# Order of the attention stage's DMA copies: quads loaded by kind, and whole quads or tiles behind a shift

## The chip, the cores and the metric

The kernel runs on one core of one Trainium2 chip. The metric is the device time of one execution in microseconds (us); the median of several runs is compared.

## The reference

The input is a float32 array of 2 batches of 512 positions of 512 features. The block is a half-weighted feed-forward, a causal attention with ALiBi bias, and the same feed-forward again:

```python
x = x + 0.5 * ffn(layernorm(x), ln_w, gate_w, up_w, down_w)   # RMS norm, silu(g) * u, inner size 1792
x = x + attention(layernorm(x), w_qkv, q_ln_w, q_ln_b, k_ln_w, k_ln_b, w_out)
x = x + 0.5 * ffn(layernorm(x), ln_w, gate_w, up_w, down_w)

# attention: 32 heads of 16 features
qkv = clip(x @ w_qkv.T, -8, 8)
q, k = layer_norm(q) * q_ln_w + q_ln_b, layer_norm(k) * k_ln_w + k_ln_b
scores = q @ k.T / 4 + slope[head] * (key - query)             # masked where key > query
y = softmax(scores) @ v @ w_out.T
```

## The kernel before

Every float32 product is made of three products of values split into a high and a low part. The kernel goes through the first feed-forward, the q, k and v products, the attention and the second feed-forward; TensorE, VectorE, ScalarE, GpSimd and SyncE each run an order of their own, written out by hand, with semaphores between them. All DMA copies are issued by SyncE, in one order and one queue.

**What the attention reads.** The normalised q and k are split and left in the tile `staged`, one row tile of 128 positions at a time, in four kinds (high and low parts of q and k). `write_staged(t, parts)` writes row tile t to the array `stacks` in HBM, one copy of 256 KB for each kind, so that heads come to lie on rows: tiles 0 to 3 are batch 0, tiles 4 to 7 batch 1. A *quad* is the data of eight heads. `load_quad(Q, e)` reads it back into `ring[Q % 4]`, a buffer of two operand sides a (0 for queries, 1 for keys); head e = 0 lies on partitions 0 to 63 and e = 1 on partitions 64 to 127. For each e there are four copies: of 16 rows (128 KB), 32 rows (256 KB), 32 rows and 16 rows, so a quad is eight copies and 1.57 MB. `load_constant(p, e)` puts the rows of the ALiBi bias into ring p, two copies of 32 and 48 KB for each e.

**Groups and steps.** A group G is four heads of a quad (two groups to a quad, 16 groups). TensorE goes through 18 steps s, with 5 units i in each. In step s it makes the first scores of group s (`first_scores`, L1238, and `mask_first`, L1262), from which VectorE takes row maxima (`take_max`, L977 and L980); the maxima are turned (L1295), taken to `m_t` by ScalarE (`take_shift`, L744) and copied by SyncE as two more rows into the ring: this is the *shift* of a group, `load_shift(G)`, four copies of 4 KB, issued in step G + 1. In step G + 2 TensorE makes the second scores with the shift in them (`mask_second`, L1262, which waits for `shift_loaded`, and `second_scores`, L1248), ScalarE the exponentials (L736) and TensorE the product with v (`probs_v`, L1312). Groups 2Q and 2Q + 1 read quad Q, so quad Q must be in its ring by step 2Q.

**SyncE's order in the attention.** `attention_loads()` first issues the constants of rings 0 and 1, `write_staged` of tiles 0 to 3, quads 0 and 1, and `write_staged(4)`. Then, for s from 1 to 16, it issues `load_shift(s - 1)`, which waits for `m_taken`, and behind it what the tables say for s: `LATE_CONSTANTS` (the constants of rings 2 and 3, at 1 and 3), `HALVES_AT` (halves e of quads) and `WRITES_AT` (tiles 5 to 7). `load_quad` waits for `qk_done` (quads 2 and 3, since rings 2 and 3 lie where the weights of q and k were), for `b_filled` (later quads: the second scores of the ring's last groups), and for `written` of all four tiles of the batch. TensorE waits for `quad_loaded` at the first unit of a group's first scores.

Of the kernel before, what the change touches and what calls it, by code (L numbers as in the profile page):

```python
# [24 lines left out]
F32 = mybir.dt.float32  # L25
# [7 lines left out]
HD = D // H  # L33
KC = D // P
TILES = B * S // P
# [18 lines left out]
RINGS = 4  # L54
ROWS = 64
# [59 lines left out]
def slot_of(c):  # L115
# [5 lines left out]
STEPS = range(NG + 2)  # L121
WO_AT = {9: 0, 10: 1}
GU_AT = {14: 0, 15: 1}
LATE_CONSTANTS = {1: 2, 3: 3}
HALVES_AT = {1: ((2, 0),), 2: ((2, 1),), 3: ((3, 0),), 4: ((3, 1),), 6: ((4, 0), (4, 1)), 7: ((5, 0),), 8: ((5, 1),),
             9: ((6, 0),), 10: ((6, 1),), 11: ((7, 0),), 12: ((7, 1),)}
WRITES_AT = {1: ((5, (0, 1)),), 2: ((5, (2, 3)),), 3: ((6, (0, 1)),), 4: ((6, (2, 3)),), 5: ((7, range(4)),)}
TURNS_AT = {(NG, 3): 0, (NG, 4): 1, (NG + 1, 1): 2, (NG + 1, 2): 3}
LOWS_AT = {(NG, 4): 0, (NG + 1, 1): 1, (NG + 1, 2): 2, (NG + 1, 3): 3}
V_FIRST = 4  # L130
# [35 lines left out]
def quad_of(G):  # L166

    return G // 2


def phys_of(Q):

    return Q % RINGS
# [7 lines left out]
def block_of(G, j):  # L181

    return 2 * (G % 2) + j
# [7 lines left out]
def build(nc, x_in, w_gu, w_down, w_qkv, w_out, ln_w, qk_norm, con, out):  # L191
    persistent = ExitStack()
    with persistent:
        def sem(name):
            return persistent.enter_context(nc.semaphore(name))
# [3 lines left out]
        def at(offset, name, shape, dt=F32):  # L199
            return nc.alloc_sbuf_tensor_at(name, shape, dt, offset=offset)  # L200
# [51 lines left out]
        ring = [at(offset, f"ring{p}", [P, 2, QT, KC, P], F32R) for p, offset in enumerate((88960, 105344, 163776, 180160))]  # L252
# [24 lines left out]
        stacks = nc.dram_tensor("stacks", (B, 2, 8, 2 * HD, KC * S), F32R, kind="Internal").ap()  # L277
# [35 lines left out]
        qk_done = sem("qk_done")  # L313
# [11 lines left out]
        quad_loaded = [sem(f"quad_loaded{p}") for p in range(RINGS)]  # L325
# [33 lines left out]
        def updates_before(f):  # L359

            return f * (FFN_UPDATES + ATT_UPDATES)
# [19 lines left out]
        def piece_source(p):  # L381
            kind, _, c = p
            if kind == "gu":
                return w_gu[c], PIECE
            if kind == "wd":
                return w_down[c], D
            return {"qk": w_qkv[c], "v": w_qkv[4 + c % 2], "wo": w_out[c % 2]}[kind], PIECE
# [16 lines left out]
        @block.sync  # L404
        def _(sp):
            def load_piece(n):

                sp.wait_ge(piece_lo, n - RAW + 1)
                source, size = piece_source(pieces[n])
                sp.dma_start(raw[:, n % RAW, 0:size], source).then_inc(raw_loaded[n % RAW], 16)  # L410

            def write_staged(t, parts=range(4)):

                b, s = t // QT, t % QT
                sp.wait_ge(z_staged, 2 * (t + 1))
                for kind in parts:
                    a, row = ((0, 0), (0, HD), (1, HD), (1, 0))[kind]
                    sp.dma_start(stacks[b, a, :, row:row + HD, 512 * s:512 * s + 512].bitcast(F32),
                                 staged[:, s, kind].rearrange("p k n -> p (k n)").bitcast(F32)).then_inc(written[s], 16)

            def load_constant(p, e):

                for a, n in ((0, 4), (1, CON_ROWS - 4)):
                    rows = slice(ROWS * e + 3 * HD, ROWS * e + 3 * HD + n)
                    sp.dma_start(ring[p][rows, a].rearrange("p t k n -> p (t k n)").bitcast(F32),
                                 con_rows[2 * p + e, 4 * a:4 * a + n].bitcast(F32)).then_inc(quad_loaded[p], 16)

            def load_quad(Q, e):

                b, i, p = Q // 4, Q % 4, phys_of(Q)  # L430
                if Q in (2, 3):
                    sp.wait_ge(qk_done, 2 * TILES)
                elif Q >= RINGS:
                    sp.wait_ge(b_filled, NU * (2 * (Q - RINGS) + 2))
                for s in range(QT):
                    sp.wait_ge(written[s], WRITES * (b + 1))
                for a, to, row, n in ((0, 0, 0, HD), (0, HD, 0, 2 * HD), (1, 0, 0, 2 * HD), (1, 2 * HD, HD, HD)):
                    rows = slice(ROWS * e + to, ROWS * e + to + n)
                    sp.dma_start(ring[p][rows, a].rearrange("p t k n -> p (t k n)").bitcast(F32),
                                 stacks[b, a, 2 * i + e, row:row + n].bitcast(F32)).then_inc(quad_loaded[p], 16)  # L440
            def load_shift(G):

                p = phys_of(quad_of(G))
                sp.wait_ge(m_taken, G + 1)
                for e in range(2):
                    rows = slice(ROWS * e + SCORED, ROWS * e + SHIFTED)
                    for j in range(2):
                        first = HD * e + 8 * j
                        sp.dma_start(ring[p][rows, 0, :, block_of(G, j), :].bitcast(F32),
                                     m_t[first:first + 8, G % 2, :].bitcast(F32)).then_inc(shift_loaded[G % 2], 16)  # L450

            def attention_loads():

                sp.wait_ge(x_updated, FFN_UPDATES)
                sp.wait_ge(con_saved, 16)
                for p in range(2):
                    load_constant(p, 0)
                    load_constant(p, 1)
                for t in range(QT):
                    write_staged(t)  # L460
                for Q in range(2):
                    for e in range(2):
                        load_quad(Q, e)
                write_staged(QT)
                for s in range(1, NG + 1):
                    load_shift(s - 1)
                    if s in LATE_CONSTANTS:
                        load_constant(LATE_CONSTANTS[s], 0)
                        load_constant(LATE_CONSTANTS[s], 1)
                    for Q, e in HALVES_AT.get(s, ()):  # L470
                        load_quad(Q, e)
                    for t, parts in WRITES_AT.get(s, ()):
                        write_staged(t, parts)
                    if s == 11:
                        load_piece(piece_no["gu", 1, 1])
                        load_piece(piece_no["wd", 1, 0])

            for t in range(TILES):
                sp.dma_start(x[:, t, :], x_in[t * P:(t + 1) * P, :]).then_inc(x_loaded[t], 16)
                if t == 0:  # L480
                    sp.dma_start(lnw_row[:, :], ln_w.broadcast_to([P, D])).then_inc(lnw_loaded, 16)
                if 1 <= t <= RAW:
                    source, n = piece_source(pieces[t - 1])
                    sp.dma_start(raw[:, t - 1, 0:n], source).then_inc(raw_loaded[t - 1], 16)
            sp.dma_start(con_rows.bitcast(F32), con).then_inc(con_saved, 16)
            sp.dma_start(wb[:, :, :], qk_norm).then_inc(wb_loaded, 16)
            for n, p in enumerate(pieces):
                if n < RAW or p == ("wd", 1, 0):
                    continue
                if p == ("gu", 1, 1):  # L490
                    attention_loads()
                else:
                    load_piece(n)
            base = updates_before(1) + TILES
            for t in range(TILES):

                sp.wait_ge(x_updated, base + t + 1)
                sp.dma_start(out[t * P:(t + 1) * P, :], x[:, t, :]).then_inc(stored, 16)
            sp.wait_ge(stored, 16 * TILES)
# [960 lines left out]
```

## Time and profile before

| | |
|---|---|
| median of 3 runs | 759.23 us (757.16 to 760.82) |
| the profiled execution | 756.44 us, span 754.6 us |
| TensorE busy | 721.9 us, 96% |
| ScalarE, VectorE, GpSimd busy | 221.8, 308.1, 268.6 us |
| DMA | 53.93 MB, 26.0% of the 16 engines' span |
| attention steps 1 to 16 | from about 330 to 490 us of the span |

The page of the profile gives for each engine the busy time, then the chain of work that ended last, followed back from the last instruction. Times of the trace are us from the span's start. A timeline row has start, duration, engine, line, operation, tiles, count, and in brackets the idle time of the engine before it with what ended it. SPq is SyncE's sequencer, whose rows are DMA issues. PEclk is the granted share of TensorE's clock.

### The profile page before, as it was taken

The numbers are of one execution on the slowest core, as the hardware profiler recorded it, in microseconds if no ns is written. First come the engines' busy times: TensorE is split into PE (matmuls) and PEld (weight loads), VectorE is DVE, ScalarE is ACT, GpSimd is POOL, SyncE is SP. The second block draws the span as 40 slices with busy tenths as digits, with TensorE's granted clock in tenths as the row PEclk, the third lists the DMA queues.
The fourth block names the chain that finished last, engine by engine and source line by source line (L and its number), as shares of the span: only waits on it lengthen the run. The fifth ranks groups of instructions, "written<-read, shape, count | busy, mean of one in ns | idle before, by whom it ended". The sixth has DMA issues, their size and how long they took to land.

```text
span 754.6 us, 10821 instructions
## 1 busy us (share of the span) xinstructions
PE 721.9 (96%) x4346; PEld 547.3 (73%) x4346; DVE 308.1 (41%) x507; ACT 221.8 (29%) x360; POOL 268.6 (36%) x244
## 2 busy tenths in 40 slices
PE   3999999999999999997899999989999999999998
PEld 1788888888888888863455565567888888888886
DVE  6521211122135576475787876737222111212111
ACT  4412210021201156614555644664121200111200
POOL 4666640056447266600041010104654510266400
PEclk9999999999999999997999999999999999999999
DMA  7122110012112215856765450010312200031011
GB/s 258 43 83 83 56 58 15 1 64 62 59 61 104 74 29 163 165 119 125 142 141 97 101 114 2 8 39 1 100 54 84 70 14 1 1 111 43 1 56 56
DMA packets 19602, 53.93 MB, mean 71 GB/s; under 512 B 2944, under 2 KB 3456, under 8 KB 17920
## 3 DMA queue, kind: packets, MB, share of 16 engines
q1 hardware_dynamic: 19552, 53.23, 26.0%
q8 instruction: 35, 0.57, 0.3%
q14 instruction: 15, 0.12, 0.1%
HBM read 42.48 MB, written 11.14 MB: 71 GB/s over the span
## 4 chain that ended last, share of the span: by engine, by line
PE 86%; DVE 4%; DMA 3%; ACT 3%; issue 2%; SPq 1%; POOL 1%; ACTq 0%; DVEq 0%
PE ps L1073 23%; PE ps L1075 23%; PE ps L1074 23%; PE ps L1312 4%; DMA ring<-m_t 2%; PE ps L1262 2%; ACT probs L736 2%; PE ps L1238 2%; DVE row_max L980 2%; PE ps L1248 1%; PE ps L1349 1%; PE ps L1325 1%; PE ps L1356 1%; DMA x<-x_in 1%; PE ps L1350 1%
## 5 line engine op out<-in xcount | busy, mean ns | idle before, releaser
L1073 PE MATMUL ps<-xt_hi,gu_hi 128*128 128x512 f32 x448 | 177.3, 396 | 0.2 <-issue 0.2
L1075 PE MATMUL ps<-xt_lo,gu_hi 128*128 128x512 f32 x448 | 176.6, 394 | 0.0
L1074 PE MATMUL ps<-xt_hi,gu_lo 128*128 128x512 f32 x448 | 176.0, 393 | 0.0
L582 POOL TENSOR_TENSOR act_lo<-act_f,act_hi 128x512 fp32r<-128x512 f32 x56 | 72.6, 1296 | 182.3 <-ACT act_hi L684 181.6
L903 DVE TENSOR_TENSOR act_f<-ps,silu_g 128x512 f32<-128x512 f32 x56 | 38.8, 692 | 229.4 <-PE ps L1075 136.9
L674 ACT ACTIVATE silu_g<-ps 128x512 f32<-128x512 f32 x56 | 33.6, 599 | 304.9 <-PE ps L1075 304.9
L736 ACT ACTIVATE probs<-ps 128x1024 f32<-128x1024 f32 x80 | 80.4, 1024 | 65.9 <-PE ps L1248 65.9
L1073 PEld LDWEIGHTS ps<-xt_hi,gu_hi 128*128 128x128 f32 x448 | 84.2, 188 | 19.9 <-issue 1.3
L1074 PEld LDWEIGHTS ps<-xt_hi,gu_lo 128*128 128x128 f32 x448 | 84.2, 188 | 19.3
L1075 PEld LDWEIGHTS ps<-xt_lo,gu_hi 128*128 128x128 f32 x448 | 84.2, 188 | 19.2
L980 DVE TENSOR_REDUCE row_max<-ps 128x2 f32<-128x768 f32 (+1 forms) x96 | 79.1, 865 | 30.3 <-PE ps L1262 30.2
L1073 PE MATMUL ps<-wd_hi,act_hi 128*128 128x512 f32 x224 | 88.4, 395 | 0.0
L1075 PE MATMUL ps<-wd_lo,act_hi 128*128 128x512 f32 x224 | 88.0, 393 | 0.0
L1074 PE MATMUL ps<-wd_hi,act_lo 128*128 128x512 f32 x224 | 87.9, 392 | 0.0
L558 POOL TENSOR_TENSOR gu_lo<-raw,gu_hi 128x1024 fp32r<-128x1024 f32 x28 | 69.4, 2479 | 41.5 <-DVE gu_hi L863 39.0
L892 DVE SCALAR_TENSOR_TENSOR x<-ps,x 128x512 f32<-128x512 f32 x40 | 27.6, 691 | 126.8 <-PE ps L1075 118.3
L1075 PEld LDWEIGHTS ps<-wd_lo,act_hi 128*128 128x128 f32 x224 | 42.1, 188 | 9.6
L1074 PEld LDWEIGHTS ps<-wd_hi,act_lo 128*128 128x128 f32 x224 | 42.1, 188 | 9.4
L1073 PEld LDWEIGHTS ps<-wd_hi,act_hi 128*128 128x128 f32 x224 | 42.1, 188 | 9.3
L1312 PE MATMUL ps<-probs,vext 128*17 128x256 f32 (+3 forms) x512 | 45.5, 453 | 2.4 <-ACT probs L736 2.4
L1238 PE MATMUL ps<-ring 52*128 52x512 f32 (+3 forms) x256 | 37.1, 349 | 4.2 <-ACT probs L736 3.5
L558 POOL TENSOR_TENSOR wd_lo<-raw,wd_hi 128x512 fp32r<-128x512 f32 x28 | 36.4, 1303 | 8.9 <-ACT wd_hi L658 6.0
(105 smaller groups left out, 860.1 us busy)
## 6 DMA issues: line engine op xcount, KB each, us to landing
raw<-w_gu SPq DMA_DIRECT2D x28, 512.0 KB, 3.2
stacks<-staged SPq DMA_DIRECT2D x32, 256.0 KB
ring<-stacks SPq DMA_DIRECT2D x32, 256.0 KB
raw<-w_down SPq DMA_DIRECT2D x28, 256.0 KB, 2.6
ring<-stacks SPq DMA_DIRECT2D x32, 128.0 KB
raw<-w_qkv SPq DMA_DIRECT2D x6, 512.0 KB, 3.2
x<-x_in SPq DMA_DIRECT2D x8, 256.0 KB, 7.5
out<-x SPq DMA_DIRECT2D x8, 256.0 KB, 2.0
```

The lines of the kernel that those rows point to most:

```text
L558: nc.gpsimd.tensor_tensor(lo, v, hi.bitcast(F32), ALU.subtract).then_inc(piece_lo, 1)
L582: nc.gpsimd.tensor_tensor(act_los[f][:, slot_of(c), at], act_fs[f][:, n % 2, :], act_his[f][:, slot_of(c), at].bitcast(F32), ALU.subtract) ...
L674: nc.scalar.activation(silu_gs[f][:, n % 2, :], ps[:, 2 * (n % 2), :], ACT.Silu).then_inc(silu_done, 1)
L736: nc.scalar.activation(probs[:, idx % PROBS, 0:2 * w].rearrange("p (e n) -> p e n", e=2), ps[:, bank:bank + 2, 0:w], ACT.Exp).then_inc(exp ...
L892: nc.vector.scalar_tensor_tensor(out=x[:, t, :], in0=ps[:, bank, :], scalar=scale, in1=x[:, t, :], op0=ALU.mult, op1=ALU.add).then_inc(x_u ...
L903: nc.vector.tensor_tensor(act_fs[f][:, n % 2, :], ps[:, 2 * (n % 2) + 1, :], silu_gs[f][:, n % 2, :], ALU.mult).then_inc(act_f_ready, 1)
L980: last = nc.vector.tensor_reduce(row_max[:, G % 2, :, j, qt], ps[:, bank:bank + 2, col:col + w], mybir.AxisListType.X, ALU.max)
L1073: nc.tensor.matmul(dst, w[0], v[0], start=first, stop=False)
L1074: nc.tensor.matmul(dst, w[1], v[0], start=False, stop=False)
L1075: return nc.tensor.matmul(dst, w[0], v[1], start=False, stop=last)
L1238: nc.tensor.matmul(ps[:, bank + e, col:col + w].rearrange("p (t n) -> p t n", n=P), ring[p][rows, 0, qt, block_of(G, j), :], ring[p][rows, ...
L1312: last = nc.tensor.matmul(ps[32 * s:32 * s + VW, PV, kc * P:S], vext[:, b, kc, head_of(G, e, j), :], probs[:, (NU * G + i) % PROBS, e * wi ...
```

## The change

- `load_quad(Q, e)` becomes `load_quad(Q, a)`: it loads one operand side of a quad, and its four copies alternate between e = 0 and e = 1.
- `HALVES_AT` puts both sides of a quad in one step: quads 2 to 7 at 1, 3, 6, 8, 10, 12.
- `WRITES_AT` puts all four kinds of a tile in one step: tiles 5, 6, 7 at 2, 4, 5.
- The constants of rings 2 and 3 are issued ahead of the loop, behind `write_staged(4)`, with a wait for `qk_done`; `LATE_CONSTANTS` goes.

```diff
-LATE_CONSTANTS = {1: 2, 3: 3}
-HALVES_AT = {1: ((2, 0),), 2: ((2, 1),), 3: ((3, 0),), 4: ((3, 1),), 6: ((4, 0), (4, 1)), 7: ((5, 0),), 8: ((5, 1),),
-             9: ((6, 0),), 10: ((6, 1),), 11: ((7, 0),), 12: ((7, 1),)}
-WRITES_AT = {1: ((5, (0, 1)),), 2: ((5, (2, 3)),), 3: ((6, (0, 1)),), 4: ((6, (2, 3)),), 5: ((7, range(4)),)}
+HALVES_AT = {1: ((2, 0), (2, 1)), 3: ((3, 0), (3, 1)), 6: ((4, 0), (4, 1)), 8: ((5, 0), (5, 1)), 10: ((6, 0), (6, 1)),
+             12: ((7, 0), (7, 1))}
+WRITES_AT = {2: ((5, range(4)),), 4: ((6, range(4)),), 5: ((7, range(4)),)}
...
             def load_constant(p, e):
 
+                if p >= 2:
+                    sp.wait_ge(qk_done, 2 * TILES)
                 for a, n in ((0, 4), (1, CON_ROWS - 4)):
...
-            def load_quad(Q, e):
+            def load_quad(Q, a):
...
-                for a, to, row, n in ((0, 0, 0, HD), (0, HD, 0, 2 * HD), (1, 0, 0, 2 * HD), (1, 2 * HD, HD, HD)):
-                    rows = slice(ROWS * e + to, ROWS * e + to + n)
-                    sp.dma_start(ring[p][rows, a].rearrange("p t k n -> p (t k n)").bitcast(F32),
-                                 stacks[b, a, 2 * i + e, row:row + n].bitcast(F32)).then_inc(quad_loaded[p], 16)
+                for to, row, n in (((0, 0, HD), (HD, 0, 2 * HD)), ((0, 0, 2 * HD), (2 * HD, HD, HD)))[a]:
+                    for e in range(2):
+                        rows = slice(ROWS * e + to, ROWS * e + to + n)
+                        sp.dma_start(ring[p][rows, a].rearrange("p t k n -> p (t k n)").bitcast(F32),
+                                     stacks[b, a, 2 * i + e, row:row + n].bitcast(F32)).then_inc(quad_loaded[p], 16)
...
                 for Q in range(2):
-                    for e in range(2):
-                        load_quad(Q, e)
+                    for a in range(2):
+                        load_quad(Q, a)
                 write_staged(QT)
+                for p in range(2, RINGS):
+                    load_constant(p, 0)
+                    load_constant(p, 1)
                 for s in range(1, NG + 1):
                     load_shift(s - 1)
-                    if s in LATE_CONSTANTS:
-                        load_constant(LATE_CONSTANTS[s], 0)
-                        load_constant(LATE_CONSTANTS[s], 1)
-                    for Q, e in HALVES_AT.get(s, ()):
-                        load_quad(Q, e)
+                    for Q, a in HALVES_AT.get(s, ()):
+                        load_quad(Q, a)
```

## Rows read from the trace of the kernel before

**Rows 1.** The page: the chain that ended last, its shares by line.
```profile
PE ps L1073 23%; PE ps L1075 23%; PE ps L1074 23%; PE ps L1312 4%; DMA ring<-m_t 2%; PE ps L1262 2%; ACT probs L736 2%; PE ps L1238 2%; DVE row_max L980 2%; PE ps L1248 1%; PE ps L1349 1%; PE ps L1325 1%; PE ps L1356 1%; DMA x<-x_in 1%; PE ps L1350 1%
```

**Rows 2.** Timeline of TensorE: the first instructions of steps 2 to 8.
```profile
336.63 0.26 PE L1262 MATMUL ps<-before_half,ident_half 64*128 64x64 bf16 x4
...
350.40 0.26 PE L1262 MATMUL ps<-before_half,ident_half 64*128 64x64 bf16 x4 [2.76 <-DMA ring<-m_t]
...
361.69 0.26 PE L1262 MATMUL ps<-before_half,ident_half 64*128 64x64 bf16 x4
...
372.48 0.26 PE L1262 MATMUL ps<-before_half,ident_half 64*128 64x64 bf16 x4 [2.17 <-DMA ring<-m_t]
...
381.08 0.26 PE L1262 MATMUL ps<-before_half,ident_half 64*128 64x64 bf16 x4
...
389.65 0.26 PE L1262 MATMUL ps<-before_half,ident_half 64*128 64x64 bf16 x4
...
400.57 0.26 PE L1262 MATMUL ps<-before_half,ident_half 64*128 64x64 bf16 x4 [1.21 <-DMA ring<-m_t]
```

**Rows 3.** Chain in order of time (start, us, what): shifts 1, 3 and 6.
```profile
342.69 7.66 DMA ring<-m_t
...
366.92 5.51 DMA ring<-m_t
...
394.94 5.59 DMA ring<-m_t
```

**Rows 4.** Timeline of SyncE's DMA issues.
```profile
313.46 2.44 SPq L418 DMA_DIRECT2D stacks<-staged  x4
332.07 2.67 SPq L449 DMA_DIRECT2D ring<-m_t  x4
334.79 1.44 SPq L425 DMA_DIRECT2D ring<-con_rows  x4
...
384.26 2.66 SPq L449 DMA_DIRECT2D ring<-m_t  x4
387.60 3.56 SPq L439 DMA_DIRECT2D ring<-stacks  x8
...
438.57 2.59 SPq L449 DMA_DIRECT2D ring<-m_t  x4
...
450.67 2.59 SPq L449 DMA_DIRECT2D ring<-m_t  x4
```

**Rows 5.** SyncE's waits: line, what ended them, us in total, times, longest.
```profile
SPq L449 <- ACT m_t L744: 93.9, 16, 16.2
```

**Rows 6.** Stretches: us, busy of PE, PEld, DVE, ACT, POOL, PEclk, DMA share, GB/s.
```profile
344.00:347.60 3.60, 3.35 (x52) 1.97 (x48) 2.22 (x4) 1.94 (x2) 0.00 (x0) 1.00 1.00 251
347.60:350.40 2.80, 0.04 (x5) 0.01 (x2) 0.67 (x3) 0.00 (x0) 0.00 (x0) 1.00 0.73 118
350.80:357.70 6.90, 6.90 (x53) 2.88 (x49) 3.74 (x4) 3.92 (x5) 0.00 (x0) 0.51 0.27 84
...
372.50:376.00 3.50, 3.44 (x47) 2.26 (x49) 2.41 (x2) 2.93 (x5) 0.00 (x0) 1.00 0.48 101
```

**Rows 7.** Stretches of the DMA alone: constants, quads 0 and 1, tile 4's writes.
```profile
256.50:263.00 6.50, 6.50 (x34) 5.43 (x33) 2.75 (x7) 1.20 (x2) 0.94 (x2) 1.00 0.25 53
308.00:310.00 2.00, 2.00 (x13) 1.65 (x12) 1.21 (x2) 1.10 (x3) 1.92 (x3) 1.00 0.98 197
311.00:313.00 2.00, 2.00 (x13) 1.65 (x12) 0.49 (x1) 1.37 (x4) 1.10 (x2) 1.00 0.90 131
...
306.50:324.90 18.40, 18.40 (x99) 14.29 (x98) 9.33 (x13) 8.54 (x20) 7.87 (x8) 1.00 1.02 171
325.00:330.70 5.70, 5.70 (x40) 4.04 (x40) 3.77 (x7) 0.00 (x0) 0.00 (x0) 1.00 0.50 181
```

**Rows 8.** Timeline of VectorE and TensorE around shift 0.
```profile
337.83 0.50 PE L1238 MATMUL ps<-ring 52*128 52x512 f32 x2 [0.65 <-DVE row_max L980]
...
339.60 1.22 DVE L980 TENSOR_REDUCE row_max<-ps 128x2 f32<-128x1024 f32 x1
```

## The prediction

> **What bounds the kernel now.** I read the page's chain first [rows 1]: most of it is TensorE in the two feed-forward stages (L1073 to L1075), which the change does not touch. What the change touches stands in the chain as "DMA ring<-m_t", 2%: the shift. In step s TensorE starts with the second scores of group s-2, and these wait for the four small copies of load_shift(s-2), which SyncE issued in the step before. The timeline of TensorE at the step starts [rows 2] gives the period. Undisturbed steps take 8.60 and 8.57 us (372.48 to 381.08, 381.08 to 389.65). Four are longer: 13.77 us (to 350.40, of it 2.76 idle for shift 1), 11.29 us (350.40 to 361.69), 10.79 us (2.17 idle for shift 3) and 10.92 us (1.21 idle for shift 6). The chain [rows 3] shows why: after its last issue shift 1 needs 7.66 us, shift 3 5.51 us and shift 6 5.59 us.
>
> SyncE's timeline [rows 4] shows what lay ahead of these three in the one queue: ahead of shift 1 four constant copies, half a quad and half a tile of pieces (from 334.79 on), ahead of shift 3 the same kinds, ahead of shift 6 a whole quad (eight issues from 387.60, 3.56 us). SyncE is not late itself: it waited 93.9 us in 16 waits for the shift's data [rows 5], so it has room in every step. The shift is late because its few packets stand behind data in the queue. The 11.29 us step has another reason. Between 350.8 and 357.7 TensorE's granted clock was 0.51, the lower of its two levels (1.2 GHz), with TensorE busy throughout [rows 6]; just before, from 347.6 to 350.4, it had been busy for 0.04 us. The idle 2.2 us ahead of 372.5 were followed by a granted clock of 1.00 [rows 6]. So the stall for shift 1 costs twice, the other two only themselves.
>
> **The change part by part.** Bytes, copies and instructions stay the same (64 quad copies, 32 writes, 16 constant copies); places in SyncE's queue change. The data ahead of each shift becomes: shift 1: quad 2 whole; shift 2: tile 5 whole; shift 3: quad 3 whole; shift 4: tile 6 whole; shift 5: tile 7, as now; shift 6: quad 4, as now; shifts 8, 10 and 12: quads 5, 6 and 7 whole; shifts 7, 9 and 11: nothing. Each of the last six has half a quad ahead now, and none of them made TensorE wait. A whole tile is no danger: shift 5 has one ahead now, and its step starts on time at 389.65 [rows 2].
>
> What a whole quad does, shift 6 shows: from the quad's first issue (387.60) to the shift's release (394.94 + 5.59 = 400.53) 12.93 us [rows 3, 4]. If T is the start of one shift's issue, the quad behind it starts at T + 2.7 (four issues, 2.66 us [rows 4]), so the next shift arrives at T + 15.6. It is wanted at T + 13.9 to 14.0: a shift's issue starts 3.18 us after its step (384.26 against 381.08), and the step that wants the next shift starts two periods of 8.57 us after that step. So a whole quad as it moves now makes a shift 1.7 us late.
>
> **Relief** is the part that no row shows. The copies of a quad now alternate between partitions 0 to 63 and 64 to 127, and nothing follows in the queue behind shifts 6, 8 and 10 where now a half quad does. Lower bound 0: where the present order passes from one half to the other, two 16-row copies (262 KB) meet, and 311 to 313 shows 131 GB/s, so they went one behind the other; 32-row copies gave 197 [rows 7]. Upper bound: the two first quads (3.15 MB) fill 306.5 to 324.9, 9.2 us each [rows 7], and the fastest mixed traffic, 251 GB/s between 344 and 347.6 [rows 6], would need 6.3 us: 2.9 us. I take 1.0, near the lower end, because the boundary row is of the same copies in the same queue. Were the order wrong for the memory, relief could also be negative (last rival).
>
> The Trainium skill speaks against any: "DMA: Bandwidth & Descriptors", section "Rules for kernel authors", says of two transfers to disjoint partition halves not to bother, since they serialize on the same engines. The 131 GB/s agree. By that rule relief is what the empty queue behind the shift gives, and the sum is that of the second rival below.
>
> With relief 1.0 the terms are:
> - Shift 1: the constants no longer stand between shift 0 and the quad, so quad 2 starts issuing at 334.8. Plus 12.93, minus 1.0, is 346.7; I add 1.0 because the constants may still be moving on some engines (below): 347.7. It is wanted at 350.40 - 2.76 = 347.64. Gain 2.76 - 0.1 = 2.7 (without relief 1.7).
> - The clock: with that idle gone, step 350.40 to 361.69 should take 8.57: gain 2.7 (0 if the clock falls all the same).
> - Shift 3: 0.7 late instead of 2.17: gain 1.5 (0.5 to 2.2).
> - Shift 6: its quad starts later, since SyncE waits for tile 7's writes (387.60 against 386.92, the end of shift 5's issues); it is wanted at 400.57 - 1.21 = 399.36 and comes at 399.5: gain 1.0 (0 to 1.2).
> - Shifts 8 and 10: 0.7 late each where none is now: loss 1.4 (0 to 3.4). Shift 12 has room, since with a projection in the step the shifts come 12.1 us apart (438.57 to 450.67 [rows 4]).
> - The constants of rings 2 and 3: eight issues at once behind write_staged(4), whose own end at 315.90, with SyncE then idle to 332.07 [rows 4]; their new wait for qk_done is long met, since TensorE was at v_product by then, and only shift 0 is queued behind it. But their packets stand ahead of shift 0. The tile's writes keep the queues busy to 330.7 [rows 7], and eight such copies alone took from 256.5 to 263.0 [rows 7]. That puts shift 0 at about 337.4, wanted at 336.63. VectorE hides it: the next scores, which TensorE makes behind the second scores from 337.83 to about 338.4, are taken by VectorE only at 339.60 [rows 8], so about 1 us is free. Without that cover it costs 0.8; I take a loss of 0.3 (0 to 1.7).
>
> The quads themselves: each is wanted by first_scores right behind the second scores that want the shift, and lands ahead of that shift in the queue, so it makes no wait of its own. Waits of load_quad for b_filled and written are met as now, as a quad is never loaded earlier than its first half was, apart from its second half.
>
> **The sum:** 2.7 + 2.7 + 1.5 + 1.0 - 1.4 - 0.3 = 6.2 us. The profiled execution took 756.44 us (span 754.6, 1.8 around it): it becomes 750.2. It lies 2.8 below the median of the runs, 759.23, so the median becomes 753.0. What is late next is the step itself, the alternation of ScalarE's exponentials and TensorE at 8.57 us, so no more than the excess of the four steps can be had.
>
> **The rivals.**
> 1. Halves move side by side. If a quad takes 7.5 us or less instead of 9.2, all shifts are on time: 2.76 + 2.72 + 2.17 + 1.21 = 8.9, median 750.3. For it: the mixed traffic's 251 GB/s, by which the queue can move a quad that fast; against it: the 131 GB/s at the boundary.
> 2. The stalls are handed on. With relief 0, shifts 1, 3, 6, 8, 10 are late by 1.1, 1.7, 1.2, 1.7, 1.7: the gains are 1.7 + 2.7 + 0.5, the losses 3.4 + 0.3: 1.2 us, median 758.0; and 760.7 if the clock falls all the same. This is the case in which the alternation does not do what it says.
> 3. Slower: the new order makes a quad take longer, because a shorter run of copies to each half leaves the engines to wait for one another at seven changes of half in a quad instead of one. Five shifts then wait behind it, so 1 us more per quad costs 5 us: 759.2 - 1.2 + 5d. From d = 0.24 us on nothing is gained, from 1.0 us (a ninth of a quad) it is more than 0.5% slower; at 1.8 us, and with the clock falling again, 769.7. For it: 16-row copies are slow already; against it: at the one change that the rows show, the rate stayed that of 16 rows.
>
> **How the numbers follow.** Forecast 753.0: 0.46. Rival 1: 0.20. Rival 2: 0.22. Rival 3: 0.12. A change of 0.5%, 3.8 us, is about what a measurement of this kernel can tell from none. The forecast's own spread (the clock term alone is 2.7) puts 0.04 of it inside that bound: faster 0.62, within 0.5% 0.26, slower 0.12. The range goes from rival 1 less the runs' own spread of 1.6 to rival 2 without the clock term: 748.7 to 760.7.
>
> **What would show it.** Right: the step that ended at 350.40 ends near 347.7 without a long idle stretch, the lower clock between 350 and 358 is gone, the idle of shift 3 is under 1 us, and steps 10 and 12 show a short new idle for the shift. Relief is read directly: from the first issue of quads 3, 5 and 6 to the release of the shift behind, 11.9 us instead of 12.93. Wrong: 12.9 or more there; a TensorE wait of over 1 us at the start of step 2 for shift 0; or a lower clock in the same place.

## The result and the profile after

The changed kernel takes 746.92 us (median of 6 runs, 745.80 to 748.08) against 759.32 us (6 runs, 756.61 to 761.26): ratio 0.9839, 95% interval 0.9814 to 0.9864, 12.4 us faster. It lies below the range of the prediction. A repetition on another chip gave 746.90 against 759.75, ratio 0.983 (0.9785 to 0.9875).

| | before | after |
|---|---|---|
| median | 759.32 us | 746.92 us |
| profiled execution, span | 756.44, 754.6 us | 746.30, 744.4 us |
| TensorE's waits for the shift | 2.76, 2.17, 1.21 us | none |
| steps 2, 3, 4, 7 | 13.77, 11.29, 10.79, 10.92 us | 9.55, 8.55, 8.56, 9.62 us |

The page of the changed kernel, the chain that ended last by line:

```profile
PE ps L1075 24%; PE ps L1077 24%; PE ps L1076 24%; PE ps L1314 4%; PE ps L1264 2%; ACT probs L738 2%; PE ps L1240 2%; DVE row_max L982 2%; PE ps L1250 2%; PE ps L1095 1%; PE ps L1327 1%; PE ps L1351 1%; PE ps L1358 1%; PE ps L1352 1%; PE ps L1164 1%
```

"DMA ring<-m_t", 2% in [rows 1], is no longer among the largest. TensorE's timeline at the starts of steps 2 to 12, as in [rows 2]:

```profile
336.88 0.26 PE L1264 MATMUL ps<-before_half,ident_half 64*128 64x64 bf16 x4
...
346.43 0.26 PE L1264 MATMUL ps<-before_half,ident_half 64*128 64x64 bf16 x4
...
354.98 0.26 PE L1264 MATMUL ps<-before_half,ident_half 64*128 64x64 bf16 x4
...
363.54 0.26 PE L1264 MATMUL ps<-before_half,ident_half 64*128 64x64 bf16 x4
...
380.65 0.26 PE L1264 MATMUL ps<-before_half,ident_half 64*128 64x64 bf16 x4
...
390.27 0.26 PE L1264 MATMUL ps<-before_half,ident_half 64*128 64x64 bf16 x4
...
407.40 0.26 PE L1264 MATMUL ps<-before_half,ident_half 64*128 64x64 bf16 x4
...
425.25 0.26 PE L1264 MATMUL ps<-before_half,ident_half 64*128 64x64 bf16 x4
```

No row has an idle time in brackets: shift 1 (346.43), shift 3 (363.54), shift 6 (390.27), shift 8 (407.40) and shift 10 (425.25) are all there when wanted. The last one only just: the chain that ended last shows it released at 421.15 + 4.06 = 425.21.

```profile
421.15 4.06 DMA ring<-m_t
```

SyncE's timeline, for the arrival times below, as in [rows 4]:

```profile
316.25 4.24 SPq L426 DMA_DIRECT2D ring<-con_rows  x8
332.31 2.68 SPq L451 DMA_DIRECT2D ring<-m_t  x4
335.17 3.56 SPq L441 DMA_DIRECT2D ring<-stacks  x8
...
349.61 2.63 SPq L451 DMA_DIRECT2D ring<-m_t  x4
352.41 3.56 SPq L441 DMA_DIRECT2D ring<-stacks  x8
...
396.18 3.56 SPq L441 DMA_DIRECT2D ring<-stacks  x8
...
413.35 4.84 SPq L441 DMA_DIRECT2D ring<-stacks  x8
```

From a quad's first issue to the step that wants the shift behind it (which did not wait) are 346.43 - 335.17 = 11.3, 363.54 - 352.41 = 11.1 and 407.40 - 396.18 = 11.2 us, where quad 4 to shift 6 took 12.93 before [rows 3, 4]; the arrivals lie at or below these times. Quad 6 to shift 10, the one arrival that the chain gives, took 425.21 - 413.35 = 11.9 us: its eight issues were spread over 4.84 us, and two copies of weights were issued behind the shift. Stretches (columns as in [rows 6]), of the two first quads and of steps 2 and 3:

```profile
306.90:315.00 8.10, 8.10 (x41) 6.64 (x40) 4.13 (x7) 6.07 (x15) 5.14 (x6) 1.00 1.06 207
...
307.00:323.40 16.40, 16.40 (x91) 12.78 (x89) 7.34 (x11) 8.55 (x20) 7.61 (x8) 1.00 1.01 193
...
336.90:346.40 9.50, 7.36 (x97) 4.11 (x97) 8.65 (x13) 5.16 (x6) 0.00 (x0) 1.00 0.85 159
346.40:355.00 8.60, 8.31 (x115) 4.65 (x113) 6.61 (x12) 5.45 (x7) 0.00 (x0) 1.00 0.55 153
```

The two quads move at 193 GB/s, where 18.40 us at 171 GB/s stood in [rows 7]: 8.2 us for a quad instead of 9.2. The granted clock stays at 1.00 (2.4 GHz) in both steps; the stretch of 0.51 in [rows 6] is gone.

### The profile page after: what moved, and what is told of

Its sections match the earlier page's. It is cut to its first block, busy times and chain, and to the rows that moved or that the text cites. A ratio compares the mean times of both kernels' runs of the same rounds, so it can differ in the third digit from the quotient of the medians.

```text
span 744.4 us, 10821 instructions
## 1 busy us (share of the span) xinstructions
PE 718.4 (97%) x4346; PEld 546.2 (73%) x4346; DVE 309.7 (42%) x507; ACT 221.6 (30%) x360; POOL 268.9 (36%) x244
## 4 chain that ended last, share of the span: by engine, by line
PE 89%; DVE 4%; ACT 3%; DMA 1%; issue 1%; POOL 1%; SPq 0%; ACTq 0%; DVEq 0%
PE ps L1075 24%; PE ps L1077 24%; PE ps L1076 24%; PE ps L1314 4%; PE ps L1264 2%; ACT probs L738 2%; PE ps L1240 2%; DVE row_max L982 2%; PE ps L1250 2%; PE ps L1095 1%; PE ps L1327 1%; PE ps L1351 1%; PE ps L1358 1%; PE ps L1352 1%; PE ps L1164 1%
## 5 line engine op out<-in xcount | busy, mean ns | idle before, releaser
L1314 PE MATMUL ps<-probs,vext 128*17 128x256 f32 (+3 forms) x512 | 43.7, 437 | 2.4 <-ACT probs L738 2.4
L541 POOL TENSOR_SCALAR rstd<-mean_var 128x1 f32<-128x1 f32 x24 | 12.4, 515 | 77.4 <-DVE mean_var L826 77.0
```

Of the source, the lines that this page charges most:

```text
L1314: last = nc.tensor.matmul(ps[32 * s:32 * s + VW, PV, kc * P:S], vext[:, b, kc, head_of(G, e, j), :], probs[:, (NU * G + i) % PROBS, e * wi ...
```

## The experiments

Four things had to be told apart: the early constants, the alternation of the halves, the tables (whole quads and tiles), and the clock.

**The alternation undone.** In the changed kernel, the copies of a quad go half by half again (lines left out are marked):

```diff
-            def load_quad(Q, a):
+            def load_quad(Q, e):
...
-                for to, row, n in (((0, 0, HD), (HD, 0, 2 * HD)), ((0, 0, 2 * HD), (2 * HD, HD, HD)))[a]:
-                    for e in range(2):
...
+                for a, to, row, n in ((0, 0, 0, HD), (0, HD, 0, 2 * HD), (1, 0, 0, 2 * HD), (1, 2 * HD, HD, HD)):
...
```

> The changed kernel's tables and early constants, but the eight copies of a quad go half by half again (four to partitions 0 to 63, then four to 64 to 127). Theory (half the relief is the alternation, half is that no quad follows behind the shift): from a quad's first issue to the release of the shift behind it 11.9 us instead of the 10.9 of the changed kernel; shifts 1, 3, 8 and 10 come some 0.4 to 1.0 us late each, median 749 to 750. Rival (the alternation does nothing, copies to the two halves go one behind the other in any order; the empty queue did it all): 10.9 us, no waits, median 747. Rival (the alternation did it all): 12.9 us, five stalls of 1 to 2 us, median 753 to 756.

Measured: 750.87 us, ratio 0.991 (0.9881 to 0.9939). TensorE's step starts that waited, with that of step 8, which did not (393.53), and of SyncE the rows of quads 4 and 5:

```profile
338.66 0.26 PE L1263 MATMUL ps<-before_half,ident_half 64*128 64x64 bf16 x4 [1.59 <-DMA ring<-m_t]
...
366.71 0.26 PE L1263 MATMUL ps<-before_half,ident_half 64*128 64x64 bf16 x4 [0.66 <-DMA ring<-m_t]
...
393.53 0.26 PE L1263 MATMUL ps<-before_half,ident_half 64*128 64x64 bf16 x4
...
411.34 0.26 PE L1263 MATMUL ps<-before_half,ident_half 64*128 64x64 bf16 x4 [0.62 <-DMA ring<-m_t]
...
430.46 0.26 PE L1263 MATMUL ps<-before_half,ident_half 64*128 64x64 bf16 x4 [1.33 <-DMA ring<-m_t]
```
```profile
381.73 3.57 SPq L440 DMA_DIRECT2D ring<-stacks  x8
...
399.43 3.56 SPq L440 DMA_DIRECT2D ring<-stacks  x8
```

Quad 5 to shift 8 takes 411.34 - 399.43 = 11.9 us, with nothing queued behind that shift; with the alternation it is at most 11.2. Quad 4 to shift 6, with nothing behind, takes at most 393.53 - 381.73 = 11.8 us, where the same quad and shift took 12.93 before, with half a quad behind. So the relief has two parts: about 1.0 for the half quad that is gone from behind the shift, and at least 0.7 for the alternation. Not every copy behind a shift costs this: shift 3 of this run, with the four writes of tile 6 behind it, came 366.71 - 354.85 = 11.9 us after its quad's first issue. The theory held, but for one thing that it did not have: the first wait, 1.59 us, is for shift 0. Without the alternation quads 0 and 1 end later, and the early constants behind them come to stand in front of shift 0; the run with the constants alone, below, shows the same wait, 0.97 us, where the kernel before had none.

**The alternation alone.** The kernel before, with only the changed `load_quad(Q, a)`; tables and constants as before.

> The kernel before with one thing changed: quads are loaded by operand side with the copies alternating between the halves of the partitions; tables and constants as before. Theory (the alternation is half the relief): quad 4 to shift 6 12.0 us instead of 12.93, TensorE's three waits for the shift 1.8, 1.3 and 0.3 us instead of 2.76, 2.17 and 1.21, median 755 to 757. Rival (alternation does nothing): 12.9 us and 759. Rival (alternation did it all): shift 6 without a wait, median 751 or less.

Measured: 753.16 us, ratio 0.9948 (0.9915 to 0.998).

```profile
348.56 0.26 PE L1263 MATMUL ps<-before_half,ident_half 64*128 64x64 bf16 x4 [2.26 <-DMA ring<-m_t]
...
395.07 0.26 PE L1263 MATMUL ps<-before_half,ident_half 64*128 64x64 bf16 x4 [0.38 <-DMA ring<-m_t]
```

Quad 4, issued from 382.94 on, took 12.1 us to shift 6 (395.07), as expected, and that wait nearly went. Shift 3 had no wait at all, which was more than expected. Shift 1 kept a wait of 2.26 us, and yet it came sooner: 348.56 - 332.16 = 16.4 us after the start of shift 0's issue, against 350.40 - 332.07 = 18.3 before. The wait shrank less than that because step 2 ran at a granted clock of 1.00 here and took 9.6 us without its wait, where it took 11.0 before, in part at 0.51 (the row stands in the part on the prediction).

**The constants late again.** In the changed kernel, at steps 1 and 3, behind the shift and ahead of the quad:

```diff
-                for p in range(2, RINGS):
-                    load_constant(p, 0)
-                    load_constant(p, 1)
                 for s in range(1, NG + 1):
                     load_shift(s - 1)
+                    if s in (1, 3):
+                        load_constant(2 + s // 2, 0)
+                        load_constant(2 + s // 2, 1)
```

> The changed kernel, but the constants of rings 2 and 3 are issued at steps 1 and 3 behind the shift and ahead of the quad, as in the kernel before. Theory (the constants cost no more than their issues): quads 2 and 3 start 1.5 us later, so shifts 1 and 3, which now come just in time, are 1.5 us late each: median 750. Rival (they go by a few DMA engines alone and hold those up, the ones that the shift needs): 3 us or more late each, with a lower clock behind the first, median 754 or more. Rival (room left): 747.

Measured: 759.26 us, ratio 1.0012 (0.998 to 1.0043): the whole gain is gone. The first expectation fell; the second, 3 us or more late, held for shift 3. TensorE's waiting step starts, and SyncE from shift 2 on:

```profile
349.95 0.26 PE L1264 MATMUL ps<-before_half,ident_half 64*128 64x64 bf16 x4 [1.89 <-DMA ring<-m_t]
...
372.38 0.34 PE L1264 MATMUL ps<-before_half,ident_half 64*128 64x64 bf16 x4 [4.01 <-DMA ring<-m_t]
```
```profile
354.38 2.63 SPq L451 DMA_DIRECT2D ring<-m_t  x4
357.05 1.45 SPq L426 DMA_DIRECT2D ring<-con_rows  x4
358.68 4.70 SPq L441 DMA_DIRECT2D ring<-stacks  x8
```

From the start of shift 2's issue to the release of shift 3 are 372.38 - 354.38 = 18.0 us; in the changed kernel at most 363.54 - 349.61 = 13.9. Four copies of 160 KB together, 1.45 us to issue, cost at least 4 us.

**Half a quad behind the shift.** The changed kernel with quads 5 to 7 one side a step (`HALVES_AT` 7 to 12: (5, 0), (5, 1), (6, 0), (6, 1), (7, 0), (7, 1)).

> The changed kernel, but quads 5 to 7 are loaded one operand side a step (steps 7 to 12), so that half a quad stands behind shift 6 in the queue, as in the kernel before, and behind shifts 7 to 11. Theory (what follows in the queue delays the shift's arrival by about 1 us): quad 4 to shift 6 11.9 us instead of 10.96, step 7 ends 0.2 us late, no other change: median 747.0 to 747.5, the sign being the release and not the time. Rival (what follows makes no difference): 10.96 us, median 747.

Measured: 746.07 us, ratio 0.9851 (0.9819 to 0.9884). The rows of quad 4 and of shift 6's release:

```profile
379.36 3.56 SPq L441 DMA_DIRECT2D ring<-stacks  x8
```
```profile
387.07 4.24 DMA ring<-m_t
```

Shift 6 came 387.07 + 4.24 - 379.36 = 11.95 us after quad 4's first issue, as the theory had it, with a wait of 0.26 us; in the changed kernel it was there without a wait at 11.7 us (390.27 against 378.56), so of the expected 1.0 us this pair shows at least 0.25. The time is the same: whole quads for 5 to 7 bring nothing that the measurement tells.

**The constants alone.** The kernel before, with only the constants of rings 2 and 3 moved behind `write_staged(4)`; order of the copies and tables as before.

> The kernel before with one thing changed: the constants of rings 2 and 3 are issued early, behind write_staged(4); order in a quad and tables as before. Theory now (the constants' copies, which keep a few DMA engines busy that the shift needs too, were most of the lateness of shifts 1 and 3): shifts 1 and 3 come without a wait, shift 6 is still 1.2 us late, shift 0 is some 1.5 us late as in the run with the halves in order: median 749 to 751. Rival (alternation and tables are needed as well for shifts 1 and 3): each still over 1 us late, 753 to 756.

Measured: 750.90 against 759.13 us, ratio 0.9897 (0.9851 to 0.9943), two thirds of the whole gain. TensorE waited twice, for shift 0 and for shift 6:

```profile
337.80 0.26 PE L1263 MATMUL ps<-before_half,ident_half 64*128 64x64 bf16 x4 [0.97 <-DMA ring<-m_t]
...
392.65 0.34 PE L1263 MATMUL ps<-before_half,ident_half 64*128 64x64 bf16 x4 [1.46 <-DMA ring<-m_t]
```

Shifts 1 and 3 come without a wait, with the same half quad and half tile ahead of them as in [rows 4]. So in the kernel before it was not these that made them late, but the four constant copies. The short stall for shift 6 was followed by 10 us at the lower clock, and step 8 took 405.16 - 392.65 = 12.5 us instead of 8.6:

```profile
392.60:402.60 10.00, 9.95 (x71) 5.27 (x73) 3.74 (x4) 4.06 (x6) 0.00 (x0) 0.50 0.38 67
```

So it is not the stall for shift 1 alone that can cost twice, as the prediction read from [rows 6]; the idle time here was 1.46 us, shorter than the 2.2 us that stood there ahead of a granted clock of 1.00.

**The tables undone.** The changed kernel with the two tables of the kernel before.

> The changed kernel with the tables of the kernel before: early constants and alternating copies, but halves of quads and of tiles at steps 1 to 12. Theory (the whole quads and tiles behind a shift bring nothing of their own): 746 to 747.5, no wait of TensorE for a shift over 0.5 us. Rival (the tables carry part of the gain): 749 or more, with shifts 1 or 3 late.

Measured: 747.43 us, ratio 0.9857 (0.9818 to 0.9895); TensorE's waits for a shift add up to 0.2 us. The tables carry nothing that the measurement tells.

**As many bytes on more partitions.** The changed kernel, with unused copies at steps 1 and 3 where the constants stood, in a spare buffer:

```diff
+            def load_spare(half):
...
+                sp.wait_ge(v_done, TILES)
+                for n, size in enumerate((512, 768, 512, 768)):
+                    first = 64 * half + 16 * n
+                    sp.dma_start(spare_rows[first:first + 16, 0:size], w_gu[n][first:first + 16, 0:size]).then_inc(spare, 16)
...
```

> The changed kernel with four extra copies (160 KB, the bytes of one ring's constants, unused data) issued at steps 1 and 3 between the shift and the quad, each on 16 partitions where the constants go to 4 or 6. Theory (the constants hold up the shift because they go to few partitions by few DMA engines): shift 1 comes 1.6 (issues) to 2.4 us later than in the changed kernel, 15.7 to 16.5 us after the start of shift 0's issue (14.1 in the changed kernel, 18.3 with the late constants), median 749 to 752. Rival (any 160 KB ahead in the queue do the same): 18.3 us and 755 to 760.

Measured: 749.20 us, ratio 0.9893 (0.9863 to 0.9923). Step 3 started at 348.42 without a wait for shift 1, at most 16.2 us after shift 0's issue (332.27), which is no test, since a granted clock of 0.50 from 340 to 346 made step 2 longer. For shift 3:

```profile
351.61 2.63 SPq L460 DMA_DIRECT2D ring<-m_t  x4
354.28 1.79 SPq L450 DMA_DIRECT2D spare_rows<-w_gu  x4
356.25 4.78 SPq L443 DMA_DIRECT2D ring<-stacks  x8
```
```profile
367.02 0.26 PE L1277 MATMUL ps<-before_half,ident_half 64*128 64x64 bf16 x4 [1.41 <-DMA ring<-m_t]
```

367.02 - 351.61 = 15.4 us, against 18.0 with the constants and at most 13.9 with nothing: the same bytes on 16 partitions cost at least 1.5 us, on 4 and 6 partitions at least 4, so 2.6 us of the constants' price go with their shape. With the same bytes, more partitions also mean shorter rows (2 and 3 KB instead of 8), and the spare copies read another array; no run parts these. [Rows 7] bear on it: alone, eight such constant copies took 6.5 us at a DMA share of 0.25. That the reason is the number of DMA engines is argued, not shown. The Trainium skill, "DMA: Bandwidth & Descriptors", section "Why a DMA increments its semaphore by 16 and not by 1", says that a copy runs on as many engines as the largest number up to 16 that divides the outermost count of both its sides, and on the lowest-numbered ones. For 4 or 6 rows that would be the 4 or 6 lowest, and the shift's two rows would use two of the same; no trace here shows the engines one by one, but the share of 0.25, a quarter of 16 engines, agrees.

**Shift 1 behind a tile as well.** The changed kernel with tile 5 written at step 1, ahead of shift 1.

> The changed kernel, but tile 5 is written at step 1 behind quad 2 and so ahead of shift 1, not at step 2. Theory (a stall at shift 1 costs twice, since TensorE's granted clock falls behind it): shift 1 is 4 to 5 us late, the granted clock goes to 0.5 for some us behind it, step 3 takes 10 to 11.3 us instead of 8.6, median 753 to 756. Rival (the stall costs itself alone): 751 to 752, step 3 8.6 us at a granted clock of 1.00.

Measured: 753.12 us, ratio 0.9926 (0.9905 to 0.9947). The wait, and the stretches of the wait, of the time behind it and of the end of step 3:

```profile
350.73 0.34 PE L1264 MATMUL ps<-before_half,ident_half 64*128 64x64 bf16 x4 [4.36 <-DMA ring<-m_t]
```
```profile
346.30:350.70 4.40, 0.06 (x4) 0.00 (x0) 0.70 (x3) 0.00 (x0) 0.00 (x0) 0.81 0.40 152
350.70:359.20 8.50, 8.47 (x60) 4.12 (x61) 3.74 (x4) 3.93 (x5) 0.00 (x0) 0.50 0.05 17
359.20:362.70 3.50, 3.25 (x51) 2.02 (x49) 2.12 (x5) 1.94 (x2) 0.00 (x0) 0.99 1.00 187
```

Step 3 runs to 362.76, 12.03 us instead of 8.55. The stall of 4.4 us costs 3.5 us more in the step behind it, through the lower clock; that a stall for shift 1 can cost twice, as the prediction read from [rows 6], holds.

**Two and two.** In a side, two copies go to one half, then two to the other (the loop over e stands outside the one over the pieces).

> The changed kernel, but within a side the copies go two to one half of the partitions, then two to the other, instead of one and one: four runs to a half in a quad instead of eight (the kernel before has two). Theory (each change of half lets some DMA engines move on while others still write to the other half): quads 0 and 1 together 17.2 to 18.0 us, between the 16.4 of the changed kernel and the 18.4 of the kernel before; a quad's first issue to the release of the shift behind it 11.2 to 11.6 us. Rival (it is the order of the kinds, not the changes of half): 16.4 and 10.9 us as in the changed kernel. Median 747 to 750.

Measured: 746.43 us in 2 runs. Quad 4 (378.63) was 11.6 us ahead of a step 8 that did not wait (390.28), which decides nothing. Step 5 did wait, 0.34 us, for shift 3: it started 364.09 - 352.57 = 11.5 us after quad 3's first issue, as the theory had it, where the changed kernel has at most 11.1. The traffic of the first quads says the same:

```profile
306.90:315.00 8.10, 8.10 (x40) 6.62 (x40) 4.32 (x7) 5.88 (x15) 5.32 (x6) 1.00 1.00 195
```

In the same stretch: 178 GB/s before and with the halves in order (one change of half in a quad), 195 here (three changes), 207 in the changed kernel (seven). More changes, more traffic.

**Copies of 16 rows first, half by half.** In each half the order 16, 16, 32, 32 rows.

> The changed kernel, but half by half, and in each half the two copies of 16 rows before the two of 32. Theory (the changes of half are what helps, and there is one in a quad as before): quads 0 and 1 together 18.4 us, quad 4 to shift 6 11.8 us, median 750 to 751. Rival (copies of 16 rows behind one another are what helps): 17.5 us or less.

Measured: 752.02 us in 2 runs; 174 GB/s in the same stretch. So it is the changes of half that help, and not small copies side by side; why they help, no run shows. Unexpectedly TensorE waited 4.29 us for shift 0 in this order; why so much more than the 1.59 us of the first experiment stays open.

**The changed kernel again.**

> The changed kernel itself, beside the two others on the same chip. All theories: 746 to 748; quads 0 and 1 together 16.4 us.

Measured: 746.90 us, 203 GB/s in that stretch and 189 over 16.4 us; no wait for a shift.

The parts together: medians in us, and the ratio to the kernel before on the same chip, since they come from several chips, on which that kernel took 757.1 to 759.8.

| | half by half | alternating |
|---|---|---|
| constants late, tables before | 759.3 (1) | 753.2 (0.995) |
| constants late, tables changed | not run | 759.3 (1.001) |
| constants early, tables before | 750.9 (0.990) | 747.4 (0.986) |
| constants early, tables changed | 750.9 (0.991) | 746.9 (0.984) |

The early constants alone bring about 8 us, the alternation 3.5 to 4 more, the tables nothing once the constants are early. With late constants the whole quads and tiles do harm. No version is faster than the changed kernel beyond the measurement.

## Why the prediction was wrong

The direction and the mechanism (late shifts, and a lower clock behind the first) were right; the gain was forecast at 6.2 us and is 12.4. Two steps failed. The term "relief" was taken at 1.0 us and is at least 1.7. And the clock was counted once, behind shift 1, from one execution ("the other two only themselves"); it fell elsewhere too. By the prediction's own steps:

- *Shift 1*, 2.7: the 2.76 is gone, but not for the reason given. The prediction costed the constants at the time of their issues plus 1.0 us of remaining traffic, and laid the lateness to "data in the queue". The constants alone make shift 1 late (with them moved, and all the data still there, it does not wait); their price ahead of a quad is at least 4 us.
- *The clock*, 2.7: step 3 gives back 11.29 - 8.55 = 2.74. But step 2 gives 13.77 - 9.55 = 4.22, 1.46 more than its stall. In that step of the kernel before the granted clock was also low for a while, which the prediction did not count:

```profile
340.50:344.00 3.50, 3.12 (x24) 1.50 (x24) 2.72 (x4) 1.15 (x2) 0.00 (x0) 0.51 0.78 92
```

  So "wanted at 347.64" was read from a step that was itself slowed; at a granted clock of 1.00 TensorE would have waited for shift 1 from about 346.2 on. That the clock held in step 2 of the changed kernel's profile is luck and not the change. In the run with half a quad behind the shift, the same program as the changed kernel up to step 6, it fell there without a wait for shift 0, and step 2 took 347.70 - 336.98 = 10.7 us:

```profile
342.40:345.40 3.00, 3.00 (x22) 1.27 (x16) 1.21 (x2) 0.85 (x2) 0.00 (x0) 0.50 0.70 100
```

  With the tables of before and with the spread copies it fell there as well. Three runs of the changed kernel with a mean granted clock of 1.0 took 745.80 to 746.30 us, two with 0.995 took 747.62 and 748.08.
- *Shift 3*, 1.5, measured 10.79 - 8.56 = 2.23; *shift 6*, 1.0, measured 10.92 - 9.62 = 1.30; *shifts 8 and 10*, a loss of 1.4, measured none. These four are one mis-sized term, the relief: taken at 1.0, it is at least 1.7 (12.93 to 11.2 or less), just what the prediction said would make every shift timely. The first rival put its condition as a quad of 7.5 us; a quad takes 8.2, and the half quad that no longer stands behind the shift gave the rest. The step that failed is the choice of a value near the lower end because of the 131 GB/s at one change of half. The lower bound of 0 gave nothing to what had stood behind the shift, which half by half brought about 1.0 by itself. And with seven changes of half the quads move faster (207 against 178 GB/s), which that row did not foretell. Nor did the rule that was weighed with it, of the Trainium skill, "DMA: Bandwidth & Descriptors", section "Rules for kernel authors"; here the measurement differs from it.
- *Constants ahead of shift 0*, a loss of 0.3: none, but only thanks to the alternation, which ends quads 0 and 1 two us sooner; without it 1.0 and 1.6 us were measured.

Together the four steps give 4.22 + 2.74 + 2.23 + 1.30 = 10.5 us, the span 10.2. The other 2 us of the 12.4 lie in what the profile was set against: the profiled execution before was 2.9 us below the median of its runs, that of the changed kernel 0.6. The runs of the kernel before spread with their granted clock (beside the first experiments: 754.85 us at 0.995, 760.18 at 0.986, 762.3 at 0.987), and the profiled one, at 0.993, was one of the better. So a kernel that no longer lets the clock fall gains in its median what one good execution does not show. Where it fell in the slower runs no trace shows; with the constants alone it fell for 10 us behind the stall for shift 6, which the prediction counted without it. Of the 6.2 us that the forecast missed, about 2.7 are thus the relief and the constants. About 1.5, in step 2, took both an earlier shift 1 (347.7 was forecast, 346.43 at the latest came) and a clock that held, and about 2 are the difference between one execution and the median.

The range ended at rival 1's 750.3 less 1.6. Relief of the full size would have given that rival's sum; the uncounted low clock and the spread of the runs before carried the result out of the range.

The third rival fell: the new order is quicker, not slower. The second, stalls handed on, is what the changed kernel does half by half, but for a smaller loss: 750.9 us and not 758.0, since its relief is then about 1.0 and not 0.

## What to carry to other kernels

A small copy that somebody waits for is not late by the bytes ahead of it alone: four copies to 4 and 6 partitions, 160 KB, held it up at least 4 us, the same bytes on 16 partitions, in shorter rows, 2.6 us less. So move copies to few partitions to where nothing is waited for, before reordering large ones. Where large copies go to one half of the partitions each, alternate them. Where a stall can pull the clock down, count the step behind it again, whichever stall it is, and measure against the median of the runs and their granted clocks, not against one execution.

## What was not expected of the hardware

- Copies to the two halves of the partitions, one and one, moved 207 GB/s where four and four moved 178; two and two lay between, at 195.
- With nothing queued behind it, a shift behind a quad arrived about 1 us sooner than with half a quad behind (at most 11.8 against 12.93 us, quad 4 and shift 6, half by half both times); four writes of a tile behind a shift showed no such cost (11.9).
- Idle 4.4 us of TensorE were followed by 8.5 us at a granted clock of 0.50, idle 2.2 us by none [rows 6], but idle 1.46 us, in the run with the constants alone, by 10 us at 0.50.
